# A transformer decoder block with a retrieval feed-forward: the expert gather with Z stationary, TensorE tables and sums, Silu, and token-ordered weights

## The chip, the cores and the metric

One core of a Trainium2 chip runs the whole program. The metric is the device time of one execution in microseconds (us), as the median of several runs. Lower is better. The engines are named as in the profile: PE is TensorE, PEld its loading of weights, DVE is VectorE, ACT is ScalarE, POOL is GpSimd, SP is SyncE, which here only issues DMAs.

## The reference

Eight sequences of 128 tokens with 256 features go through three sublayers, each followed by a residual sum and a layer norm: a gated scan, a WKV recurrence against a second input, and a feed-forward that looks experts up. The change is in the third one.

```python
x = layernorm(x + gated_scan(x, W, b))
x = layernorm(x + wkv(time_decay, time_first, x, ctx))

# the feed-forward; silu(v) = v * sigmoid(v)
h = silu(x @ W_up.T + b_up)                  # 1024 wide
h = h @ W_down.T + b_down                    # 128 wide
q = (h @ W_q.T) in 2 halves x 8 heads x 64
sim = q . keys                               # 45 keys a head and half
scores, idx = top_k(sim, 8)                  # per half
all_scores = sx[:, None] + sy[None, :]       # 64 pairs a head
sc, pk = top_k(all_scores, 8)
indices = (ix * 45 + iy)[pk]                 # one of 2048 experts
z = silu((h . down_embed[indices]) * softmax(sc))
out = sum(z * up_embed[indices])             # over 8 heads x 8 picks
x = layernorm(x + out)
```

## The kernel before

Tokens are worked through in four groups of 256: two sequences (`PAR` = 2) of `T` = 128 tokens. A pair index t stands for token t of both sequences. Each token has 64 picks (`SLOTS`: 8 heads by 8), so a pair has 128, one per partition or column. An expert number is split into a row a (`NROW` = 128) and a column b (`NB` = 16).

Nothing is gathered from memory. For every token, Z = down_embed . h is computed for all 2048 experts (`z`, line 1086) and kept as three bf16 parts in `Z3`, whose sum is the f32 value (`z` on ACT, line 508). A token's 64 values are then picked with one-hot matrices:

- `rows` (line 296) sends the row numbers of all picks through memory, broadcast over the partitions, into `oh_row`; `row` on DVE (line 846) compares them with the partition number. That gives a one-hot of 128 rows by 128 picks for each pair, in four quarters of 32 pairs.
- `gather` on PE (line 1123) multiplies: the one-hot of 64 picks is stationary, the 16 columns of Z of that token are moving, three parts are summed, and the two sequences use two halves of the columns. 768 matmuls a group, in four quarters. The result is, for each pick, the 16 values of its row.
- `gather` on DVE (line 851) multiplies with the one-hot of the columns, `oh_col`, which `col` (line 833) makes; `gather_sum` (line 861) adds the 16.
- `weigh` (lines 532 and 866) applies softmax and silu; silu is written as a tanh with two DVE operations. The weights are split into three bf16 parts `w3`, and `wcols` (line 878) spreads them over the columns.
- `spread` on PE (line 1139) brings the weights back to the row order with the turned one-hots (`turn_rows`, line 309, by DMA): 32-column stationary weights, four column tiles, 128 moving columns, eight eighths of 48 matmuls. ACT copies each into `AT` (line 543), PE turns it (`turn`, line 1157), ACT copies it into `A` (line 547). `outp` (line 1167) multiplies `A` by `up_embed`.

The groups overlap. `one_round(experts, mixers, ahead)`, written out by hand for each engine (lines 324, 394, 555, 909, 1188), does gather to output for one group, the up projection to the choice of experts for the next, and the two mixers for the one after. There are three rounds, a prologue, and the last group's experts alone at the end. Within an engine the order is that of the code. Between engines there are semaphores. `wkv3` is the WKV's end, which gives `y`, the input of the second layer norm (`mean` 1, `var` 1); `up` on PE waits for that norm (`s_ln`). Up's silu is two ACT instructions a chunk (lines 482 and 483) and a DVE multiply (line 757).

PSUM has eight banks. The gather uses banks 6, 7, 2 and 1, up the ring 3, 4, 6 and 7, spread banks 2 and 1, the turns bank 0.

## Time and profile before

| | us |
|---|---|
| median of three runs | 463.93 (463.69 to 464.58) |
| profiled execution, whole | 459.82 |
| profiled execution, span of the trace | 457.7 |
| PE busy | 348.2 (76%) |
| PEld busy | 291.8 (64%) |
| DVE busy | 299.4 (65%) |
| ACT busy | 198.6 (43%) |
| POOL busy | 38.3 (8%) |

The profile is one execution. Its span is 2.1 us shorter than the time of that execution, and that time is 4.1 us below the median of the three runs, so times from rows are first set against 459.82. A busy PE is not PE at its peak, because matmuls overlap and because the granted clock changes: "PEclk" of a stretch is 1.00 at 2.4 GHz and 0.50 at 1.2 GHz. f32 matmuls leave two records each in the trace, bf16 matmuls and transposes one. "issue" in brackets is time in which the engine waited for nothing that the profile shows; an arrow names what ended an idle time.

### The profile page before, as it was taken

To read this page: it belongs to the slowest core of one execution; us is meant where nothing else is said; L and a number is where in the kernel's file an instruction comes from. 1 tells how busy PE (TensorE), PEld (TensorE's weight loads), DVE (VectorE), ACT (ScalarE), POOL (GpSimd) and SP (SyncE) were. 2 spreads that over 40 slices of the span, in tenths; PEclk is the share of its full clock that TensorE was granted. 3 is DMA by queue.
4 is the path that set the end of the run, shared out by engine and by line. 5 is a ranking of instruction groups with operands and counts; after the bars stand their busy time and mean duration, and the time that the engine had idled before them with its cause. 6 is when DMAs were issued, how large, how long until landed. Compare 5 with 4: busy or idle time off the path is not lost.

```text
span 457.7 us, 12825 instructions
## 1 busy us (share of the span) xinstructions
PE 348.2 (76%) x5582; PEld 291.8 (64%) x5592; DVE 299.4 (65%) x949; ACT 198.6 (43%) x357; POOL 38.3 (8%) x38
## 2 busy tenths in 40 slices
PE   2501695764599887996898879968988799894775
PEld 2301473544498666885896768867976688893664
DVE  1297228997954889879637898798368943537101
ACT  1350353692014289770214787712055765302720
POOL 7023000005100000051000000320000000000000
PEclk9855598695557999997569999975599799755999
DMA  8800000019808200189155000892280009909000
GB/s 257 310 0 27 19 2 1 1 69 347 186 4 137 48 3 2 49 335 195 52 99 87 4 1 4 364 157 58 41 147 4 1 15 369 197 4 180 9 1 23
DMA packets 75783, 43.61 MB, mean 95 GB/s; under 512 B 68944, under 2 KB 72528, under 8 KB 73424
## 3 DMA queue, kind: packets, MB, share of 16 engines
q1 hardware_dynamic: 74672, 41.21, 35.3%
q0 software_dynamic: 480, 1.57, 1.1%
q8 instruction: 44, 0.72, 0.6%
q14 instruction: 11, 0.09, 0.1%
q10 hardware_dynamic: 576, 0.01, 0.1%
HBM read 24.83 MB, written 1.18 MB: 57 GB/s over the span
## 4 chain that ended last, share of the span: by engine, by line
PE 51%; DVE 25%; ACT 14%; issue 6%; DMA 3%; SPq 0%; DVEq 0%; ACTq 0%
PE bank L1012 35%; PE bank L1183 9%; ACT A L547 5%; PE bank L1164 4%; DVE oh_row L849 3%; DVE scr L748 3%; DVE bb L741 2%; DVE wcol L883 2%; ACT scr L482 2%; DMA wa<-attn_WT 1%; ACT scr L483 1%; DMA oh_row<-a_scratch 1%; PE bank L1102 1%; DVE scr L757 1%; DVE rstd L683 1%
## 5 line engine op out<-in xcount | busy, mean ns | idle before, releaser
L1012 PEld LDWEIGHTS bank<-Z,oh_row 128*64 128x64 bf16 x3072 | 79.7, 149 | 17.8 <-issue 17.8
L1012 PE MATMUL bank<-Z,oh_row 128*64 128x16 bf16 x3072 | 81.5, 204 | 11.7 <-issue 7.8
L514 ACT CAST Z<-bank 128x512 bf16<-128x512 f32 x96 | 50.5, 596 | 23.4 <-PE bank L1012 18.3
L1183 PE MATMUL bank<-ue,A 128*128 128x256 f32 x256 | 59.3, 379 | 0.2
L1183 PEld LDWEIGHTS bank<-ue,A 128*128 128x128 f32 x256 | 48.3, 190 | 8.3
L1012 PE MATMUL bank<-y,mean_w 128*128 128x256 f32 x32 | 13.3, 556 | 38.7 <-DVE y L751 31.2
L547 ACT COPY A<-bank 128x512 f32<-128x512 f32 x32 | 35.3, 1104 | 11.1 <-PE bank L1164 11.1
L1012 PE MATMUL bank<-aa,wup 128*128 128x256 f32 x128 | 37.4, 463 | 3.2 <-DVE aa L685 3.2
L1012 PE MATMUL bank<-hT,deT 128*128 128x256 f32 x128 | 36.4, 410 | 2.7 <-ACT Z L514 2.6
L1012 PEld LDWEIGHTS bank<-aa,wup 128*128 128x128 f32 x128 | 30.2, 239 | 9.6 <-issue 3.9
L883 DVE TENSOR_TENSOR wcol<-oh_col,w 64x1536 bf16<-64x1536 bf16 x32 | 30.4, 950 | 7.5 <-PE bank L1012 7.3
L1012 PEld LDWEIGHTS bank<-y,mean_w 128*128 128x128 f32 x32 | 7.6, 263 | 41.8 <-issue 36.2
L482 ACT ACTIVATE scr<-bank,bup_half 128x256 f32<-128x256 f32 x32 | 15.5, 484 | 42.3 <-PE bank L1012 42.2
L1012 PEld LDWEIGHTS bank<-hT,deT 128*128 128x128 f32 x128 | 31.7, 305 | 2.7 <-issue 1.4
L849 DVE TENSOR_SCALAR oh_row<-oh_row,row_id 128x4096 bf16<-128x4096 bf16 x16 | 23.8, 1512 | 13.0 <-DMA oh_row<-a_scratch 13.0
L1164 PE MATMUL bank<-ident,AT 128*128 128x128 f32 x128 | 21.6, 295 | 9.0 <-ACT A L547 8.3
L388 POOL TENSOR_TENSOR scr<-scr,vT 128x512 f32<-128x512 f32 x4 | 7.8, 1958 | 237.4 <-ACT scr L469 237.4
L757 DVE SCALAR_TENSOR_TENSOR scr<-scr 128x512 f32<-128x512 f32 x16 | 11.1, 692 | 22.3 <-ACT scr L483 22.0
L543 ACT COPY AT<-bank 128x512 f32<-128x512 f32 x32 | 19.0, 602 | 12.2 <-PE bank L1012 12.2
L772 DVE FIND_INDEX8 sidx<-sval,bank 128x8 uint32<-128x45 f32 x128 | 23.1, 203 | 0.0
L1012 PE MATMUL bank<-xT,wa 128*128 128x256 f32 x64 | 16.6, 418 | 8.5 <-DMA wa<-attn_WT 8.5
L1012 PE MATMUL bank<-sq,mean_w 128*128 128x256 f32 x32 | 14.7, 607 | 10.7 <-ACT sq L447 10.7
(135 smaller groups left out, 540.5 us busy)
## 6 DMA issues: line engine op xcount, KB each, us to landing
oh_row<-a_scratch SPq DMA_DIRECT2D x16, 1024.0 KB, 7.5
ue<-up_embed SPq DMA_DIRECT2D x1, 2048.0 KB, 10.6
wup<-W_upT SPq DMA_DIRECT2D x1, 1024.0 KB, 8.8
deT<-down_embed_T SPq DMA_DIRECT2D x1, 1024.0 KB, 6.7
out<-AT SPq DMA_DIRECT2D x4, 256.0 KB, 3.3
xT<-xT_in POOLq DMA_DIRECT2D x3, 256.0 KB, 4.0
vT<-ctxT_in POOLq DMA_DIRECT2D x3, 256.0 KB, 3.8
wa<-attn_WT SPq DMA_DIRECT2D x1, 512.0 KB, 6.7
```

What stands on the lines that cost most here:

```text
L482: nc.scalar.activation(hz[:, c, :], ps, ACT.Identity, bias=bup_half[:, c:c + 1], scale=0.5)
L514: nc.scalar.copy(Z3[:, part, 2 * n:2 * n + 2, :].rearrange("p b t -> p (b t)"), ps_ring[n % 4][:, :]).then_inc(s_zpart[part], 1)
L543: nc.scalar.copy(AT[:, n % 2, :], ps_pair[n % 2][:, :]).then_inc(s_at, 1)
L547: nc.scalar.copy(A[:, :, :, n * BANKP:(n + 1) * BANKP].rearrange("p r b t -> p t r b"), ps_turn[:, :].rearrange("p (t r b) -> p t r b", t= ...
L748: wkv_step(g, nc.vector.reciprocal(den, den))
L757: nc.vector.scalar_tensor_tensor(h1[:, c, :], h1[:, c, :], 1.0, hz[:, c, :], ALU.add, ALU.mult).then_inc(s_h1, 1)
L772: last = nc.vector.max_index(sidx[:, r, hf, h, :], sval[:, r, hf, h, :], ps[:, h * NK:(h + 1) * NK])
L849: nc.vector.tensor_scalar(o, o, row_id[:, 0:1], None, ALU.is_equal).then_inc(s_ohr, 1)
L883: last = nc.vector.tensor_tensor(wcol[rows, n % 2, :, r * NB:(r + 1) * NB, :], oh_col[rows, :, c].unsqueeze(1).broadcast_to([SLOTS, 3, NB, ...
L1012: return nc.tensor.matmul(out_, lhsT, rhs, start=start, stop=stop)
L1164: last = nc.tensor.transpose(ps_turn[:, q * P:(q + 1) * P], AT[:, n % 2, q * P:(q + 1) * P], ident[:, :])
L1183: last = nc.tensor.matmul(ps_out[r][:, 0:D], A[:, r, b, :], ue[:, b, :], start=False, stop=b == NB - 1, skip_group_check=True)
```

## The change

It has these parts.

- **Gather turned round.** Z is stationary, 32 columns (two sequences by 16) of one pair; the whole one-hot of the pair, 128 picks, is moving. Four pairs use four column tiles (`TILES`). Eight eighths of 48 matmuls instead of four quarters of 192. `Z3` is stored so that the 32 columns of a pair lie 32 elements apart; ACT's `z` writes it in runs of 32.
- **Column table.** The result now has the 32 columns on partitions and the picks along the free dimension, so the one-hot of the column is made there: `table` on PE spreads the (negated) column numbers `b16` of four pairs over the partitions, `lane_columns` on ACT copies them to `b_at`, and `gather` on DVE compares with the partition's number `col_id` and multiplies in one instruction.
- **Sums by PE.** `gather_sum` is a matmul of that product (f32, 128 columns stationary) with `tile_of`, four columns; it also brings the result back to picks on partitions.
- **Silu** is an ACT function, for up and for `weigh`; the multiplies on DVE and `hz` are gone. `weigh` works in two halves of the tokens.
- **Token-ordered weights.** `A` is stored token by token: ACT's copy writes contiguously, `outp` loads its stationary weights with a stride of 32 f32 elements.
- **Order.** DVE's `wkv3`, rows 2 and 3 and `col` move from the end of a round to the next round's beginning, between the gathers. ACT's `wkv1` stands one `z_step` earlier. ACT does the `lane_columns` in front of `mean` 1 and `var` 1, and both `weigh` halves in front of up. PE's `mean` 1 comes after gathers 0 to 3, `var` 1 after gathers 4 and 5.
- Banks: gather 3, 6, 2, 1; table 4, 7; the sums bank 0. Constants are made by POOL at the start.

```diff
-        Z3 = sb("Z3", [P, 3, NB, GT], BF16)
+        Z3 = sb("Z3", [P, 3, NQ, NB * PAR, QP], BF16)
-        A_own = sb("A", [P, NB, PAR, T], F32)
-        A = A_own[:, :, :, :].rearrange("p b r t -> p r b t")
+        A_own = sb("A", [P, T, PAR, NB], F32)
+        A = A_own[:, :, :, :].rearrange("p t r b -> p r b t")
+        Z_in = [Z3[:, part].rearrange("p q c t -> p c q t") for part in range(3)]
+        Z_of = [Z3[:, part] for part in range(3)]
...
@@ ACT @@
-                    nc.scalar.activation(hz[:, c, :], ps, ACT.Identity, bias=bup_half[:, c:c + 1], scale=0.5)
-                    last = nc.scalar.activation(h1[:, c, :], ps, ACT.Tanh, bias=bup_half[:, c:c + 1], scale=0.5)
-                last.then_inc(s_act_h, 1)
+                    last = nc.scalar.activation(h1[:, c, :], ps, ACT.Silu, bias=bup[:, c:c + 1])
+                last.then_inc(s_h1, 1)
...
-                nc.scalar.copy(Z3[:, part, 2 * n:2 * n + 2, :].rearrange("p b t -> p (b t)"),
-                               ps_ring[n % 4][:, :]).then_inc(s_zpart[part], 1)
+                nc.scalar.copy(Z_in[part][:, 4 * n:4 * n + 4],
+                               ps_ring[n % 4][:, :].rearrange("p (c q t) -> p c q t", c=4, t=QP)).then_inc(s_zpart[part], 1)
...
+            def lane_columns(g, n):
+                act.wait_ge(s_table, g * NBANK + n + 1)
+                if n >= 2:
+                    act.wait_ge(s_gused, g * NBANK + n - 1)
+                nc.scalar.copy(b_at[:, n % 2], ps_table[n % 2][:, :].rearrange("p (q s) -> p q s", s=P)).then_inc(s_b_at, 1)
...
             def one_round(experts, mixers, ahead):
+                for n in range(6):
+                    lane_columns(experts, n)
                 mean(mixers, 1)
+                lane_columns(experts, 6)
+                lane_columns(experts, 7)
                 var(mixers, 1)
-                up(mixers, 0)
-                weigh(experts)
-                for n in range(1, 4):
+                weigh(experts, 0)
+                weigh(experts, 1)
+                for n in range(4):
                     up(mixers, n)
...
@@ DVE @@
             def gather(g, n):
-                dve.wait_ge(s_g, g * NQ + n + 1 + BASE)
+                dve.wait_ge(s_g, g * NBANK + n + 1 + BASE)
+                dve.wait_ge(s_b_at, g * NBANK + n + 1)
                 if n >= 2:
-                    dve.wait_ge(s_gsum, g * NQ + n - 1)
-                nc.vector.tensor_tensor(
-                    zsel[n % 2], ps_gather[n][:, :].rearrange("p (t b) -> p t b", b=NB),
-                    oh_col[:, :, n * QP:(n + 1) * QP].rearrange("p b t -> p t b"), ALU.mult).then_inc(s_gused, 1)
+                    dve.wait_ge(s_gsum, g * NBANK + n - 1)
+                nc.vector.scalar_tensor_tensor(
+                    zsel[n % 2], b_at[:, n % 2], col_id[:, 0:1],
+                    ps_gather[n % 4][:, :].rearrange("p (q s) -> p q s", s=P), ALU.is_equal, ALU.mult).then_inc(s_gused, 1)
...
             def one_round(experts, mixers, ahead):
                 gather(experts, 0)
+                gather(experts, 1)
+                wkv3(mixers)
+                row(experts, 2)
+                row(experts, 3)
+                gather(experts, 2)
+                gather(experts, 3)
                 mean(mixers, 1)
-                gather_sum(experts, 0)
-                gather(experts, 1)
-                gather_sum(experts, 1)
+                gather(experts, 4)
+                gather(experts, 5)
+                weigh1(experts, 0)
                 var(mixers, 1)
-                gather(experts, 2)
-                gather_sum(experts, 2)
-                gather(experts, 3)
-                gather_sum(experts, 3)
-                up(mixers, 0)
-                weigh(experts)
-                up(mixers, 1)
-                up(mixers, 2)
+                gather(experts, 6)
+                gather(experts, 7)
+                col(experts)
+                weigh2(experts, 0)
                 wcols(experts, 0)
-                up(mixers, 3)
+                weigh1(experts, 1)
+                weigh2(experts, 1)
                 wcols(experts, 1)
...
@@ PE @@
-                pe.wait_ge(s_ohr, g * NQ + n + 1)
-                for i in range(QP):
-                    t = n * QP + i
+                if n >= 4:
+                    pe.wait_ge(s_gused, g * NBANK + n - 3)
+                if n % 2 == 0:
+                    pe.wait_ge(s_ohr, g * NQ + n // 2 + 1)
+                for q in range(QUADS):
                     for part in range(3):
-                        for r, rows in enumerate(half_rows):
-                            last = mm(ps_gather[n][rows, i * NB:(i + 1) * NB], oh_row[:, t, rows],
-                                      Z_of[part][:, t, r, :], part == 0, part == 2)
+                        for j in range(TILES):
+                            t = (n * QUADS + q) * TILES + j
+                            last = mm(ps_gather[n % 4][j * PAR * NB:(j + 1) * PAR * NB, q * P:(q + 1) * P],
+                                      Z_of[part][:, t // QP, :, t % QP], oh_row[:, t, :], part == 0, part == 2)
                 last.then_inc(s_g, 1)
+            def table(g, n):
...
+                for q in range(QUADS):
+                    t = (n * QUADS + q) * TILES
+                    block, u = slice(t // BLOCK * BLOCK, (t // BLOCK + 1) * BLOCK), t % BLOCK
+                    last = mm(ps_table[n % 2][:, q * P:(q + 1) * P],
+                              neg_pick[block, u:u + TILES, :].rearrange("p j c -> p (j c)"), b16[block, :], True, True)
+                last.then_inc(s_table, 1)
+            def gather_sum(g, n):
...
+                for q in range(QUADS):
+                    t = (n * QUADS + q) * TILES
+                    last = mm(ps_zs[:, t:t + TILES], zsel[n % 2][:, q, :], tile_of[:, :], True, True)
+                last.then_inc(s_gsum, 1)
...
             def one_round(experts, mixers, ahead):
+                table(experts, 0)
+                table(experts, 1)
                 gather(experts, 0)
-                mean(mixers, 1)
                 gather(experts, 1)
-                var(mixers, 1)
+                table(experts, 2)
+                table(experts, 3)
                 gather(experts, 2)
                 gather(experts, 3)
+                gather_sum(experts, 0)
+                gather_sum(experts, 1)
+                mean(mixers, 1)
+                for n in range(4, 6):
+                    table(experts, n)
+                    gather(experts, n)
+                    gather_sum(experts, n - 2)
+                var(mixers, 1)
+                for n in range(6, 8):
+                    table(experts, n)
+                    gather(experts, n)
+                    gather_sum(experts, n - 2)
+                gather_sum(experts, 6)
+                gather_sum(experts, 7)
                 for j in range(4):
                     up(mixers, j)
```

In the last group DVE does rows 2 and 3, `col`, gathers 0 to 5, both parts of the first `weigh` half, gathers 6 and 7, `wcols` 0, the second half and the other `wcols`; ACT does all eight `lane_columns` and then both `weigh` halves; PE does table, gather and the sum of two eighths before in turn.

## Rows read from the trace of the kernel before

**Rows 1.** The page: the chain that ended last, shares by engine.

```profile
PE 51%; DVE 25%; ACT 14%; issue 6%; DMA 3%; SPq 0%; DVEq 0%; ACTq 0%
```

**Rows 2.** Timeline of PE, second round: start us, us, engine, line, operation, idle before.

```profile
204.76 3.48 PE L1012 MATMUL bank<-Z,oh_row 128*64 128x16 bf16 x167
...
212.55 2.04 PE L1012 MATMUL bank<-y,mean_w 128*128 128x256 f32 x4 [2.18 <-DVE y L751]
...
223.28 10.41 PE L1012 MATMUL bank<-Z,oh_row 128*64 128x16 bf16 x384
233.63 9.27 PE L1012 MATMUL bank<-aa,wup 128*128 128x256 f32 x32
...
246.53 1.13 PE L1012 MATMUL bank<-scr,wdn 128*128 128x256 f32 x4 [1.04 <-DVE scr L757]
248.23 2.69 PE L1012 MATMUL bank<-score_w,hT 128*128 128x360 f32 x8 [0.56 <-ACT hT L490]
```

**Rows 3.** Windows: length, busy us by engine, PEclk, DMA share, GB/s.

```profile
204.80:209.00 4.20, 3.44 (x168) 3.31 (x167) 4.13 (x4) 0.22 (x1) 0.35 (x1) 1.00 1.11 118
223.30:233.60 10.30, 10.30 (x385) 10.30 (x384) 4.18 (x4) 1.96 (x3) 0.00 (x0) 0.50 0.02 5
424.00:436.00 12.00, 8.38 (x263) 6.67 (x261) 1.91 (x2) 9.08 (x11) 0.00 (x0) 1.00 0.01 3
```

**Rows 4.** Timeline of DVE, end of the first round and start of the second.

```profile
197.79 0.69 DVE L737 TENSOR_TENSOR scr<-scr,vT 128x512 f32<-128x512 f32 x1 [2.70 <-ACT scr L467]
...
201.92 4.32 DVE L849 TENSOR_SCALAR oh_row<-oh_row,row_id 128x4096 bf16<-128x4096 bf16 x2
...
211.71 0.69 DVE L751 TENSOR_TENSOR y<-scr,x 128x512 f32<-128x512 f32 x1
212.32 2.48 DVE L849 TENSOR_SCALAR oh_row<-oh_row,row_id 128x4096 bf16<-128x4096 bf16 x2
214.72 1.43 DVE L840 TENSOR_TENSOR oh_col<-bT,iota_b 128x512 bf16<-128x512 bf16 x4
...
218.84 1.02 DVE L857 TENSOR_TENSOR zsel<-bank,oh_col 128x512 f32<-128x512 f32 x1
```

**Rows 5.** Timeline of PE: spread and turn, second and third round.

```profile
259.06 1.01 PE L1012 MATMUL bank<-oh_rowT,wcol 128*32 128x128 bf16 x48
260.36 0.63 PE L1164 MATMUL bank<-ident,AT 128*128 128x128 f32 x4 [0.29 <-ACT A L547]
...
358.31 1.51 PE L1012 MATMUL bank<-oh_row,wcol 128*32 128x128 bf16 x48 [2.37 <-issue]
359.75 1.11 PE L1164 MATMUL bank<-ident,AT 128*128 128x128 f32 x4
```

**Rows 6.** Timeline of PE, last group: the first two spreads, and the start of outp.

```profile
418.43 2.78 PE L1012 MATMUL bank<-oh_rowT,wcol 128*32 128x128 bf16 x96 [6.04 <-DVE wcol L883]
...
437.82 1.16 PE L1179 MATMUL bank<-ident,x2keep 128*128 128x128 f32 x8 [1.10 <-ACT A L547]
```

**Rows 7.** Groups by shape: operation xcount | busy, mean ns | idle before.

```profile
L547 ACT COPY A<-bank 128x512 f32<-128x512 f32 x32 | 35.3, 1104 | 11.1 <-PE bank L1164 11.1
L543 ACT COPY AT<-bank 128x512 f32<-128x512 f32 x32 | 19.0, 602 | 12.2 <-PE bank L1012 12.2
L514 ACT CAST Z<-bank 128x512 bf16<-128x512 f32 x96 | 50.5, 596 | 23.4 <-PE bank L1012 18.3 <-remote 3.3 <-PE bank L1102 1.6
L676 DVE TENSOR_TENSOR aa<-y,bank 128x512 f32<-128x512 f32 x4 | 2.8, 689 | 2.2 <-PE bank L1012 2.2
L857 DVE TENSOR_TENSOR zsel<-bank,oh_col 128x512 f32<-128x512 f32 x8 | 8.2, 1025 | 10.5 <-PE bank L1012 10.4
L883 DVE TENSOR_TENSOR wcol<-oh_col,w 64x1536 bf16<-64x1536 bf16 x32 | 30.4, 950 | 7.5 <-PE bank L1012 7.3
```

**Rows 8.** Windows of one tile alone (deT, then ue): PE, PEld, PEclk, DMA.

```profile
184.00:200.00 16.00, 5.33 (x20) 4.80 (x20) 1.00 0.46 179
184.00:200.00 16.00, 9.93 (x44) 8.03 (x43) 1.00 0.46 179
```

171 lines of the change are left out of this document (105 added, 66 removed).

## Prediction

> **What bounds the kernel now.** The first view is the chain of work that ended last: half of it is TensorE, a quarter VectorE (DVE) and a seventh ScalarE (ACT) [rows 1]. So no engine is the bound everywhere, and the time has to be read stage by stage. I therefore laid the middle one of the three overlapped rounds (experts of group 1, mixers of group 2) out in order of time, TensorE first [rows 2]. The reader is to see four things. The two last gather quarters run from 223.28 to 233.63 without a gap, 384 matmuls at 27 ns. The up projection cannot start before they end. `down` ends at 247.66, held in its last four matmuls by DVE's half of the silu. And TensorE waits for `y` at 212.55.
>
> The granted clock is the second view [rows 3]. It is full (2.4 GHz) when the gather starts and 0.50 (1.2 GHz) while the gather streams its 16-column matmuls, although TensorE is busy the whole time. Up then begins at half clock: its 32 records take 9.27 us [rows 2]. In the stretch of `spread` and `turn`, whose matmuls stream 128 columns, the clock is 1.00 with TensorE busy only 8.4 us of 12 [rows 3].
>
> The third view is DVE's order [rows 4]: rows 0 and 1, `wkv3` (6.15 us, from the end of those rows at 206.24 to the end of `y` at 212.40), rows 2 and 3, `col`, the output's statistics and norm, and only then the first gather multiply, at 218.84, 14 us after TensorE began to gather.
>
> **The prices.** Per group the gather's 768 matmuls become 384 of the shape of `spread` (32-column bf16 weights, four column tiles, 128 columns streamed). Eight eighths of 48 at 1.01 us each at full clock, 1.51 at half [rows 5], are 8.1 us where 768 at 27 ns were 20.8. That saves 12.7 us of TensorE. What is added:
> - `table`, four bf16 matmuls of 128 by 128 columns per eighth. No row shows one. The nearest is `turn`, four transposes of 128 by 128, 0.63 at full clock and 1.11 at half [rows 5]. The lower end is four of the 48 spread matmuls, 0.1. I take 0.6, nearest in weights and columns.
> - `gather_sum`, four f32 matmuls with 128-column weights and four streamed columns, each of which leaves two records. The upper end is the `x2keep` group of eight records with 128 columns, 1.16 [rows 6]; the lower is half of a `turn`, 0.3. I take 0.7. Together these two add 10.4 us, so on TensorE alone the gather gets only 2 us shorter; what counts is which of it lies on the path.
> - Eight `lane_columns` copies of PSUM on ACT at 0.60 [rows 7], 4.8 us, beside TensorE's gathers except the last.
> - DVE's `gather`: eight 512-column operations from PSUM. Their nearest row is `mean`'s subtraction, 0.69; the old multiply took 1.03 because it read `oh_col` turned [rows 7]. I take 0.69; 1.03 is the upper end, 2.7 us a group more. The sums leave DVE.
>
> Silu takes away one of two activations for each up chunk and all four DVE multiplies. Whether its table also serves the Tanh of `attn` no row shows. If not, a table load is added in each round; the end of `attn` is followed by DVE's `best`, which does not need it, so I count nothing, and up to 1.3 a round if that cover is missing. The two copies into `b16` stand before DVE's wait for ACT's exponential: nothing, or 0.5 a round. POOL's new constants fall into its idle time before the first `wkv3`: nothing. The DMA transposes of quarters 2 and 3 are released earlier, and the row DMAs wait for the same things as before.
>
> `A` is turned round too: its copy now writes contiguously. The strided copy takes 1.10, the contiguous one of `AT` 0.60 [rows 7]. But `spread` 6 waits for `wcols` 3 on DVE, so in a round only the three copies behind it count. Part of them is covered by TensorE: 0.8 of 1.5.
>
> In return `outp` loads `A` with a stride of 128 bytes. The weights of `z` have a stride of 64 bytes: 4.80 us for 20 loads, 240 ns, where `outp`'s contiguous ones take 8.03 for 43, 187 [rows 8]. Behind 256 streamed columns this hardly shows, a few ns in 216 ns a record; I count 0.25 us for the 64 records of a group, 1.0 in all, and the whole 53 ns as the other end.
>
> The Trainium skill ("SBUF — State Buffer", section on the DMA port swizzle) states that SBUF is read in lines of 16 bytes and that each access that crosses to a new line pays a penalty. That speaks against this change, which strides both `A` and, as weights, `Z`. The trace agrees as to the load (240 against 187 ns) but not yet as to the time; by the rule alone the sum would lose up to 13.6 us.
>
> A `spread` eighth that stands alone between `turn`s takes 1.51 at half clock [rows 5], two together 2.78 [rows 6], 1.39 each. So coming back from another shape costs 0.12, and this is already in the 1.01. The Trainium skill ("TensorEngine Tiling (Array Packing)", Key Properties) says that changing the tiling mode drains TensorE. That speaks against `table`, `gather` and `gather_sum` in turn; the trace agrees, with 0.12 as its price.
>
> **Round two, step by step, on the clock of rows 2.** TensorE ends `outp` at 204.76 - 0.8 = 204.0. ACT's exponentials of `wkv1` now stand one step earlier, so DVE's idle of 2.70 [rows 4] goes and rows 0 and 1 are done before that. Then come statistics and norm, which need `outp`'s end and about 2.2 of the 2.7 us before 218.84: DVE's gather 0 starts at 206.2. Gathers 0 and 1 take 1.4, `wkv3` 6.15: `y` at 213.75, later than before by 1.35. Rows 2 and 3 take 2.48 [rows 4], gathers 2 and 3 1.4, the subtraction 0.7: 218.3.
> TensorE meanwhile: four tables and four gathers, 6.4, and two sums to 211.8; idle for 2 us; `mean` from 213.75, taken at half clock like the 2.04 of rows 2, to 215.8; table 4 and gather 4 2.1; sum 2 0.7; table 5, gather 5, sum 3 2.3: 220.9. `var` 1.1: 222.0. Now the new wait: ACT does the square root only after `lane_columns` 6 and 7. So table 6, gather 6, sum 4 and table 7 (2.9) come first, 224.9, then the copy 0.6 and the root 0.5: 226.1. DVE, idle behind this with gathers 6 and 7 queued, does reciprocal and product in 2.45 and gathers 6 and 7 in 1.4: 230.0. The last sum ends at 230.8, and up starts there instead of 233.63.
> ACT's up is queued behind `weigh` of the second half, which DVE gives only after `col` (1.43), the first `weigh2` (1.0) and `wcols` 0 (two at 0.95 [rows 7]): 235. With up at half clock first, again 9.27, its last chunk ends at 240.0, so this wait is covered; at full clock it would be late next. Last silu 0.9, `down`'s last sixteen records to 243.7. Before: 247.66. **Gain 4.0**, the 0.8 included.
>
> Round three is alike, 4.0. In round one `y` is later by 1.2 and TensorE comes out of an idle stretch at half clock: up starts about when it did, and only the silu's 2.0 is left.
>
> **The last group.** `outp` of round three ends at 390.2. DVE then does statistics and norm, rows 2 and 3 and `col` before gather 0: 396.3. Then TensorE is dense, eighth by eighth at 2.3, until gather 7 at 408.7. ACT: copy 7, a table load, the silu, 409.9; DVE: `weigh2`, gathers 6 and 7, `wcols` 0, 414.2, and `wcols` 1 at 417.7. Before, `spread` 0 and 1 began at 418.43 [rows 6] and ran 2.78. Now they are done by 417.7, and `spread` 2 is 4.5 earlier. The remaining steps go at TensorE's 1.6 instead of some 1.95 (six, 2.1), and two `A` copies at the very end give 0.9. Gain 7.5.
>
> Sum: 2.0 + 4.0 + 4.0 + 7.5 - 1.0 = 16.5. The profiled execution took 459.8 (span 457.7 and 2.1 around it) and would take 443.3. The median of the runs shown lies 4.1 above the profiled one; keeping that distance, **447.4**.
>
> **The rivals.**
> - The clock stays full through the whole round, and the small matmuls cost their lower ends: `mean` 1.0 and up 2.0 less, tables and sums on the path 1.5 less, 4.5 in each of three rounds: 434. For it: `spread` and `turn` keep 1.00 at 70% busy. Against: at 358.31 a wait of 2.4 us was enough for a half-clock `spread` [rows 5], and the new order has two waits of 2 us and more.
> - The strided weights show in full: 53 ns for 256 records, 12.6 more than counted: 460.
> - The gain only moves: the chain over `lane_columns` 7, square root and gathers 6 and 7 is some 4 us a round longer than I have it (DVE's gathers at their upper end, table loads, fetch gaps), and the last group alone gains: 457.
> - Slower: the gather still does not raise the clock. Then each eighth costs 1.51 + 1.11 + about 0.9, 28 us a group against 21. Up starts no earlier than now and 1.5 later in rounds two and three, 2 in round one; the last group loses in its gather what the `A` copies give: 469. It decides if the granted clock between `mean` and up reads 0.50 as it does now. Against it: in the last group `spread` began at half clock [rows 6] and went on at full [rows 3].
>
> **How the numbers follow.** Forecast 0.52, own range 441 to 454; full clock 0.20; strided weights 0.10; moved only 0.06; half clock 0.12. The range from 432 to 460 takes in all but the half clock and part of the strided weights. Differences under 0.2%, 0.9 us, can't be told from none. Faster by more: 0.52 + 0.20 + 0.06 + 0.06 = 0.84; within: 0.04, the strided weights at a slightly higher price; slower: 0.12.
>
> **What would show it.** Right: a gather eighth near 1.0 with clock 1.00; `A` copies near 0.6; `down` ending about 39 us after `outp`'s end of the round before instead of 43; DVE idle before its second reciprocal, released by ACT's square root. Wrong: a sum above 1.2, an `outp` record above 225 ns, a half clock between `mean` and up, or an ACT silu that still waits for `weigh` when up is done.

## The result: slower by 1.4%

The changed kernel took 471.19 us (469.98 to 472.30), the kernel before beside it 464.25 (463.69 to 466.92). The ratio is 1.0137 with a 95% interval of 1.0091 to 1.0184. The forecast was 447.4 with a range of 432 to 460. What came is the fourth rival, "the clock stays half between mean and up, 469", which had been given 0.12. Executions of one kernel fall into two states some per cent apart; all ratios here are of executions in the faster one, which leaves out two of e2's ten and two of e7's four.

The profiled execution of the changed kernel took 471.19 with a span of 469.4. The chain of work that ended last, by engine:

```profile
PE 66%; DVE 22%; issue 4%; ACT 4%; DMA 3%; SPq 0%; DVEq 0%; ACTq 0%
```

Beside [rows 1], ScalarE has gone from 14% to 4% and TensorE from 51% to 66%: the change did take work off ScalarE's part of the path, and put more on TensorE's. The timeline of TensorE in round two of the changed kernel (start us, us, engine, line, operation, idle before) answers [rows 2]:

```profile
208.62 1.79 PE L1041 MATMUL bank<-oh_row,Z 128*32 128x128 bf16 x96
...
213.83 1.05 PE L1041 MATMUL bank<-tile_of,scr 128*128 128x4 f32 x8
...
218.03 2.05 PE L1041 MATMUL bank<-y,mean_w 128*128 128x256 f32 x4 [2.25 <-DVE y L787]
220.01 0.60 PE L1041 MATMUL bank<-b,neg_pick 32*128 32x128 bf16 x4
220.54 1.51 PE L1041 MATMUL bank<-oh_row,Z 128*32 128x128 bf16 x48
221.98 1.87 PE L1041 MATMUL bank<-tile_of,scr 128*128 128x4 f32 x8
...
238.08 1.87 PE L1041 MATMUL bank<-tile_of,scr 128*128 128x4 f32 x8 [0.99 <-DVE scr L893]
...
241.51 9.60 PE L1041 MATMUL bank<-aa,wup 128*128 128x256 f32 x32
250.95 3.62 PE L1041 MATMUL bank<-scr,wdn 128*128 128x256 f32 x16
```

Read the same three shapes at two places. Before `y` is awaited, two gather eighths take 1.79 and a sum 1.05. Behind the `mean` one eighth takes 1.51 and a sum 1.87; an eighth of table, gather and sum takes 3.77 us there (from 220.01 to 223.79). `down` (250.95) now runs in one piece; the stop of 1.04 in [rows 2] is gone. The windows show the clock (length, busy us of PE, PEld, DVE, ACT and POOL, granted clock, DMA share, GB/s), the first ahead of the wait, the second from `mean` to up:

```profile
208.00:212.00 4.00, 4.00 (x178) 3.65 (x181) 3.38 (x9) 2.34 (x6) 0.00 (x0) 1.00 1.39 203
218.00:241.40 23.40, 22.38 (x264) 19.10 (x264) 12.13 (x21) 4.98 (x10) 2.24 (x2) 0.50 0.31 69
```

TensorE is busy for 22.4 of 23.4 us, at 0.50 (1.2 GHz) throughout. The chain of work names this stretch too: from 218.03 on it stays on TensorE's matmuls up to the wait of 0.99 (start us, us, what):

```profile
218.03 19.07 PE bank L1041 x248
```

The timeline of DVE, with the first gather, `y` and the second reciprocal, answers [rows 4]:

```profile
210.31 0.74 DVE L893 SCALAR_TENSOR_TENSOR scr<-b_at,col_id,bank 128x512 f32<-128x512 bf16 x1
...
217.19 0.69 DVE L787 TENSOR_TENSOR y<-scr,x 128x512 f32<-128x512 f32 x1
...
234.88 1.75 DVE L719 RECIPROCAL rstd<-rstd 128x256 f32<-128x256 f32 x1 [6.24 <-ACT rstd L474]
```

The groups by shape (count, busy us, mean ns of one, idle before) answer [rows 7] and price the sums:

```profile
L1041 PE MATMUL bank<-tile_of,scr 128*128 128x4 f32 x128 | 28.3, 343 | 7.1 <-DVE scr L893 7.1
...
L1041 PEld LDWEIGHTS bank<-tile_of,scr 128*128 128x128 f32 x128 | 26.9, 311 | 9.3 <-issue 5.1 <-DVE scr L893 4.1
L569 ACT COPY A<-bank 128x512 f32<-128x512 f32 x32 | 19.0, 594 | 5.7 <-PE bank L1225 5.7
```

The other half of the sums (from `AT`) is as large: 56 us of TensorE in all, for four streamed columns at a time.

Where the time went is easiest to see from one sim to the next, since the sims stand once in each round. Before, they start at 153.47, 248.23 [rows 2] and 343.05, after at 156.14, 255.13 and 354.12.

| stretch | before | forecast | after |
|---|---|---|---|
| start to the first sim | 153.47 | -2.0 | 156.14 (+2.7) |
| first to second | 94.76 | -4.0 | 98.99 (+4.2) |
| second to third | 94.82 | -4.0 | 98.99 (+4.2) |
| third to the end | 114.65 | -7.5, and +1.0 for `outp` over the four groups | 115.28 (+0.6) |

The four differences add up to 11.7 us, the medians differ by 6.9: the profiled execution of the kernel before (459.82) lies 4.4 below the median of its runs beside the changed kernel, and that of the changed kernel is at its median.

The last row holds both the gain and the loss: in the last group the sums run at half clock as well (first spread 31.9 us after the last `outp` of round three, 27.8 before [rows 6]), and the cheaper copies of `A` bring most of that back.

### The profile page after: what moved, and what is told of

It reads as the page before. It is cut to its first block, busy times and chain, and to the rows that moved or that the text cites. A ratio compares the mean times of both kernels' runs of the same rounds, so it can differ in the third digit from the quotient of the medians.

```text
span 469.4 us, 10629 instructions
## 1 busy us (share of the span) xinstructions
PE 378.2 (81%) x4440; PEld 321.2 (68%) x4440; DVE 285.5 (61%) x959; ACT 193.8 (41%) x361; POOL 43.1 (9%) x47
## 4 chain that ended last, share of the span: by engine, by line
PE 66%; DVE 22%; issue 4%; ACT 4%; DMA 3%; SPq 0%; DVEq 0%; ACTq 0%
PE bank L1041 48%; PE bank L1244 12%; DVE scr L784 3%; PE bank L1225 3%; PE bank L1135 2%; DVE sidx L801 2%; DMA oh_row<-a_scratch 1%; DMA wa<-attn_WT 1%; DVE sval L796 1%; DVE rstd L719 1%; DVE scr L893 1%; DVE y L733 1%; DVE scr L782 1%; PE bank L1240 1%; DVE wcol L915 1%
## 5 line engine op out<-in xcount | busy, mean ns | idle before, releaser
L1244 PEld LDWEIGHTS bank<-ue,A 128*128 128x128 f32 x256 | 58.9, 307 | 2.5
L577 ACT CAST b_at<-bank 128x512 bf16<-128x512 f32 x32 | 18.3, 585 | 85.4 <-PE bank L1041 44.6
L1041 PE MATMUL bank<-oh_row,Z 128*32 128x128 bf16 x1536 | 41.2, 282 | 7.1 <-DVE oh_row L885 4.0
L796 DVE MAX8 sval<-bank 128x8 f32<-128x45 f32 x128 | 15.0, 195 | 47.9 <-issue 47.7
L1041 PE MATMUL bank<-y,mean_w 128*128 128x256 f32 x32 | 13.6, 567 | 37.9 <-DVE y L787 27.1
L1041 PEld LDWEIGHTS bank<-oh_row,Z 128*32 128x32 bf16 x1536 | 35.3, 157 | 11.8 <-issue 11.2
L1041 PE MATMUL bank<-tile_of,scr 128*128 128x4 f32 x128 | 28.3, 343 | 7.1 <-DVE scr L893 7.1
L1041 PEld LDWEIGHTS bank<-tile_of,scr 128*128 128x128 f32 x128 | 26.9, 311 | 9.3 <-issue 5.1
L719 DVE RECIPROCAL rstd<-rstd 128x256 f32<-128x256 f32 x8 | 14.0, 1753 | 25.7 <-ACT rstd L474 25.6
L1041 PEld LDWEIGHTS bank<-tile_of,AT 128*128 128x128 f32 x128 | 27.1, 312 | 1.7 <-issue 1.7
L1041 PE MATMUL bank<-tile_of,AT 128*128 128x4 f32 x128 | 28.1, 343 | 0.0
L565 ACT COPY AT<-bank 128x512 f32<-128x512 f32 x32 | 18.5, 586 | 20.7 <-PE bank L1041 20.7
## 6 DMA issues: line engine op xcount, KB each, us to landing
ue<-up_embed SPq DMA_DIRECT2D x1, 2048.0 KB, 10.6
```

What stands on the lines that cost most here:

```text
L565: nc.scalar.copy(AT[:, n % 2, :], ps_pair[n % 2][:, :]).then_inc(s_at, 1)
L577: nc.scalar.copy(b_at[:, n % 2], ps_table[n % 2][:, :].rearrange("p (q s) -> p q s", s=P)).then_inc(s_b_at, 1)
L719: (first_step, mix_step)[n](g, nc.vector.reciprocal(rstd[:, :], rstd[:, :]))
L796: last = nc.vector.max(sval[:, r, hf, h, :], ps[:, h * NK:(h + 1) * NK])
L1041: return nc.tensor.matmul(out_, lhsT, rhs, start=start, stop=stop)
L1244: last = nc.tensor.matmul(ps_out[r][:, 0:D], A[:, r, b, :], ue[:, b, :], start=False, stop=b == NB - 1, skip_group_check=True)
```

## Experiments

All ratios are to the kernel before on the same chip, with 95% intervals. "On the scale of 464" means the ratio times 464.25.

The theory after the comparison: the wait of 2.25 us for `y` and the sums together put the clock down, and the sums, at 1.87 us in 3.77, keep it there until up. Rivals: the wait alone does it; or the new order of the round costs the time, whatever the clock does; or the other parts of the change (Silu, the order of `A`) do not bring what they were given.

### Is it the wait or the sums?

**e1** fills TensorE's waits with matmuls whose results are thrown away:

```diff
+                pe.wait_ge(s_slotT, experts + 1 + BASE)
+                warmers(ps_ln[:, :], 5)
                 gather_sum(experts, 0)
                 gather_sum(experts, 1)
+                warmers(ps_ln[:, :], 10)
                 mean(mixers, 1)
...
+                if n == 2:
+                    pe.wait_ge(s_slotT, GROUPS + BASE)
+                    warmers(ps_ln[:, :], 16)
                 gather_sum(GROUPS - 1, n - 2)
```

> The changed kernel with extra matmuls (512 columns of bf16, results thrown away) where TensorE waits: 5 ahead of the first sum, 10 ahead of the mean in each round, 16 ahead of the first sum of the last group. They take the place of idle time (about 1.1, 2.25 and 3.4 us). Theory (the sums themselves hold the clock down): the granted clock is 1.00 at the mean and falls to 0.50 again between the mean and up; a few eighths go at full clock, 2 to 5 us a group: 452 to 468. Rival (the waits drop the clock and the sums do no harm): 1.00 through to up, an eighth takes 2.25 us and not 3.77, six of them in a round, so 9 us a group and more with mean, var and up at full clock: about 430. Third reading (the extra matmuls count for nothing): 0.50 from the same point, 470 to 473.

Measured: 456.82 us, ratio 0.9886 (0.9800 to 0.9972), 459 on the scale of 464. Two windows of round two, and the timeline of TensorE between them:

```profile
215.70:225.00 9.30, 9.30 (x152) 7.44 (x150) 7.13 (x9) 1.79 (x4) 2.24 (x2) 1.00 0.45 121
225.00:239.00 14.00, 13.01 (x141) 11.31 (x142) 7.09 (x15) 3.18 (x6) 0.00 (x0) 0.50 0.40 74
```
```profile
224.14 1.19 PE L1041 MATMUL bank<-tile_of,AT 128*128 128x4 f32 x8
225.19 2.05 PE L1041 MATMUL bank<-sq,mean_w 128*128 128x256 f32 x4
```

The clock is 1.00 at the `mean` now, where it was 0.50 in the changed kernel. It falls at 225, in the middle of an unbroken run of tables, gathers and sums, and stays at 0.50 for 14 us and more. So the stretch with the sums falls to the half clock by itself, without a wait. What the wait adds, e1 does not show, since it puts fillers ahead of the sums 0 and 1 as well; and in the changed kernel the wait did not start the half clock. The windows of the changed kernel, over the sums 0 and 1 and over the wait behind them:

```profile
213.80:215.80 2.00, 1.98 (x24) 1.86 (x16) 2.00 (x1) 0.00 (x0) 0.00 (x0) 0.99 1.28 220
216.00:218.00 2.00, 0.00 (x0) 0.00 (x1) 1.93 (x4) 0.00 (x0) 0.00 (x0) 0.50 0.87 232
```

The clock fell as the last of the two sums ended, at the very start of the wait. Ahead of the sums, gather 3 had stood still for 0.96 us with nothing in the profile to wait for. In round one the clock fell at 113.4, behind a stop of 2.18 us in gather 3 and ahead of the sums; in the last group at 406.9, within a wait of 3.36 us for DVE. It is the same in all groups that the clock then stays at 0.50 through the eighths. Part of e1's gain is lost because the fillers stand ahead of the `mean`, which starts 11.6 us after the last `outp` where the changed kernel has 9.95, although `y` is done 1.8 us before it.

**e2** puts two such matmuls behind each sum from the third eighth on, besides.

> As the one before, and two more such matmuls behind each sum from the third eighth on (0.21 us each at full clock). Theory: with wide columns between the sums the clock stays 1.00 to up, an eighth takes 2.25 + 0.43 = 2.7 us and not 3.77: 6.5 us a round, with mean, var and up at full clock 10 us, last group 7: 430 to 440. Rival (waits alone): the clock stays 1.00 as well but the two matmuls are then only a cost of 0.43 x 6 against the run before: 2.6 us a group slower than it. If columns are not what counts: 0.50 all the same and 0.85 x 6 = 5 us a group more: 490.

Measured: 459.07 us, ratio 0.9966 (0.9919 to 1.0012), 463 on the scale of 464: as fast as the kernel before, and 23 above the range I had expected. Windows of round two, and the sum 6 (its profiled execution, 466.02, was the longest of ten, so its times are a rough guide):

```profile
217.00:234.00 17.00, 16.70 (x279) 13.26 (x282) 8.18 (x11) 4.34 (x8) 2.24 (x2) 0.96 0.16 48
234.00:241.00 7.00, 5.16 (x21) 4.15 (x21) 6.78 (x14) 0.64 (x3) 0.00 (x0) 0.59 1.10 203
```
```profile
236.21 1.87 PE L1041 MATMUL bank<-tile_of,scr 128*128 128x4 f32 x8 [1.83 <-DVE scr L893]
```

The clock did what the theory says: 0.96 through the same eighths, each at the 2.7 us I had worked out. The time did not follow. The fillers put off the `mean` to 13.3 us after `outp`, and at the end TensorE waits 1.83 us for DVE's gathers, which stand behind `var`; DVE itself had waited 4.36 us for ScalarE's square root, which stands behind the copy of table 7. With the clock up, these rows point to that chain, and so to the order of the round, as the next bound.

### What about the sums keeps the clock down?

**e3** makes the sums' operands bf16, **e5** keeps f32 and swaps the roles: `tile_of` becomes the weights, and the 512 columns of `zsel` are streamed. e5 leaves out bringing the sums back to their places.

```diff
-        tile_of = sb("tile_of", [P, TILES], F32)
+        tile_of = sb("tile_of", [P, TILES], BF16)
```

That is e3's, with `zsel` a view in bf16 as well. e5's:

```diff
-                for q in range(QUADS):
-                    t = (n * QUADS + q) * TILES
-                    last = mm(ps_zs[:, t:t + TILES], zsel[n % 2][:, q, :], tile_of[:, :], True, True)
+                last = mm(bank[0][0:TILES, :], tile_of[:, :], zsel[n % 2][:, :, :].rearrange("p q s -> p (q s)"), True, True)
```

> The changed kernel with the sums' two operands in bf16 (the sums lose digits). Theory (a sum is dear because its f32 weights of 128 columns are loaded for 4 columns streamed): a sum of 4 matmuls falls from 1.78 us at half clock to about a quarter, 0.45, so 10 us a group less, of which the wait for y and VectorE's own chain take back some: 435 to 455, whatever the clock does. Rival (the time of a sum is a fixed price of so many small matmuls): no change, 469 to 473.

> The changed kernel with the roles in the sums swapped: tile_of (4 columns, f32) is the weights, zsel's 512 columns of f32 are streamed, one matmul for an eighth. The same products, but the sums land as 4 rows in place of 128 rows of 4 columns and are not brought back, so the scores are wrong. Theory (few streamed columns and many weight loads hold the clock down, not f32): the streamed 512 columns raise the clock as up's do; a sum takes about 0.9 us at full clock (f32 in up: 256 columns in 0.22 to 0.25 us a record; here twice that and more) and 1.7 at half; the clock returns to 1.00 between the mean and up: 448 to 460. Rival (f32 work of any shape): 0.50 to up, 466 to 473.

Measured: e3 440.43 us, ratio 0.9558 (0.9486 to 0.9630), 444 on the scale of 464; e5 442.13 us, ratio 0.9539 (0.9458 to 0.9621), 443. e3 is within its range, e5 is 5 below the one of its theory. First the group of e3's sums by shape, then e5's timeline of round two and two windows of it, from the wait for `y` on:

```profile
L1041 PE MATMUL bank<-tile_of,scr 128*128 128x4 bf16 x64 | 4.1, 169 | 15.4 <-DVE scr L893 15.4
```
```profile
208.65 2.05 PE L1041 MATMUL bank<-y,mean_w 128*128 128x256 f32 x4 [3.55 <-DVE y L787]
...
218.83 1.02 PE L1041 MATMUL bank<-scr,tile_of 128*4 128x512 f32 x2
```
```profile
208.20:214.90 6.70, 6.25 (x66) 3.35 (x70) 5.01 (x7) 0.58 (x1) 2.24 (x2) 0.50 0.27 81
215.00:225.10 10.10, 7.70 (x164) 3.89 (x161) 4.99 (x8) 4.32 (x9) 0.00 (x0) 1.00 0.31 59
```

Here the two readings part. e5 does the same f32 products as the changed kernel and needs about the same TensorE time a sum as that does at full clock (0.95 against 0.91 to 1.05). Still it gains as much as e3, which makes a sum almost free (4.1 us of busy time where 28.3 were). The difference is the clock: e5 also waits for `y` (3.55 us), comes out of it at half clock as the changed kernel does, and is back at 1.00 before `var`; e3 is back at 218.7, behind `var`. The changed kernel stays at 0.50 for all of the 23 us from `mean` to up. So what keeps its clock down is neither f32 nor the wait: with the shape of the sums alone changed, it comes back. e5 changes two things in that shape, the columns streamed (512 for four times 4) and the weights loaded for them (4 columns for four times 128), and no run parts the two. That the clock would also have risen with fewer of the old sums was not tried by itself.

### What does the order of the round cost?

**e6** does the changed kernel's work in another order, **e7** the same with e3's bf16 sums.

```diff
         @block.vector
...
+                row(experts, 2)
                 wkv3(mixers)
-                row(experts, 2)
-                row(experts, 3)
...
                 mean(mixers, 1)
+                row(experts, 3)
         @block.tensor
...
-                mean(mixers, 1)
                 for n in range(4, 6):
                     table(experts, n)
                     gather(experts, n)
-                    gather_sum(experts, n - 2)
+                mean(mixers, 1)
+                gather_sum(experts, 2)
+                gather_sum(experts, 3)
...
         @block.scalar
...
                 mean(mixers, 1)
+                var(mixers, 1)
                 lane_columns(experts, 6)
                 lane_columns(experts, 7)
-                var(mixers, 1)
```

> The changed kernel in another order, with the same work: on VectorE only row 2 stands ahead of y's chain and row 3 behind the mean (in the last group the rows stand between the gathers and the column table behind them); on TensorE the gathers 4 and 5 run while y is awaited; on ScalarE the square root of var stands ahead of the copies 6 and 7. Theory (the f32 sums at half clock bound TensorE from the mean to up, the order only moves the waits): the idle 2.25 us before the mean and the wait of 6.24 us at the square root go, but TensorE has its 8 x 3.77 us at half clock still: 2 to 3 us a round, 3 in the last group: 458 to 463. Rival (the order is what costs): 5 us a round and 4 in the last group: about 452.

> As e6, with the sums' operands in bf16 as in e3 (the sums lose digits). In e3 the wait for y is 5.0 us, the square root waits 2.4 us behind two copies and the sums 6 and 7 wait 3.1 us behind it. Theory: with the sums cheap, VectorE's chain from the last outp over y, mean and var to up is the bound, and here the order does count: up 3 to 5 us earlier in each round, last group 3: 423 to 431 where e3 has 440. Rival (TensorE is the bound there too): 438 to 441.

Measured: e6 449.30 us, ratio 0.9687 (0.9620 to 0.9753), 450 on the scale of 464: a little under the rival's number, and 8 below the range of my theory. e7's two executions that can be compared took 425.96 and 427.77 us where before had 463.04: 0.922, 428 on the scale of 464 and within its theory's range; two are too few for an interval. The timeline of TensorE in e6, round two, and two windows of it:

```profile
215.20 2.08 PE L1045 MATMUL bank<-y,mean_w 128*128 128x256 f32 x4
217.07 1.20 PE L1045 MATMUL bank<-tile_of,scr 128*128 128x4 f32 x8
218.13 1.03 PE L1045 MATMUL bank<-tile_of,AT 128*128 128x4 f32 x8
...
225.26 1.87 PE L1045 MATMUL bank<-tile_of,scr 128*128 128x4 f32 x8 [0.53 <-DVE scr L893]
```
```profile
210.80:217.50 6.70, 6.70 (x114) 5.56 (x114) 4.11 (x6) 1.17 (x2) 1.47 (x2) 0.50 0.48 138
217.60:224.40 6.80, 6.80 (x138) 6.06 (x138) 5.35 (x7) 3.56 (x8) 0.00 (x0) 1.00 0.07 15
```

I had expected the clock to stay down in e6, and it does not. It falls at 210.8, again with the sums 0 and 1 and although there is no wait for `y` any more; but behind gathers 4 and 5 and the `mean`, now without sums between them, it comes back at 217.6, the sums 2 to 5 run at 1.03 to 1.20, and it falls again at 224.4, for the sums 6 and 7 and the first part of up. e6 also takes away the idle 2.25 before the `mean` and most of DVE's 6.24 at the square root (1.42 are left). So order and clock are not rivals here: the order sets the waits and also where the sums stand, and e6 changed both at once.

Waits can hold the clock down too. e7's sums are almost free, and still its clock is 0.50 for 20 us of round two, in which TensorE stops four times for DVE; e9 (below), the same with its waits filled, keeps 1.00 there:

```profile
206.00:226.40 20.40, 16.40 (x217) 12.45 (x210) 16.06 (x27) 5.63 (x13) 1.47 (x2) 0.50 0.65 123
199.00:221.00 22.00, 20.72 (x308) 15.05 (x307) 19.42 (x31) 7.42 (x17) 1.46 (x2) 1.00 0.73 147
```

### The parts that were meant to gain

**e4** is the kernel before with Silu and the order of `A` alone, **e10** with the order of `A` alone:

```diff
-        A_own = sb("A", [P, NB, PAR, T], F32)
-        A = A_own[:, :, :, :].rearrange("p b r t -> p r b t")
+        A_own = sb("A", [P, T, PAR, NB], F32)
+        A = A_own[:, :, :, :].rearrange("p t r b -> p r b t")
```

and e4 besides

```diff
-                    nc.scalar.activation(hz[:, c, :], ps, ACT.Identity, bias=bup_half[:, c:c + 1], scale=0.5)
-                    last = nc.scalar.activation(h1[:, c, :], ps, ACT.Tanh, bias=bup_half[:, c:c + 1], scale=0.5)
+                    last = nc.scalar.activation(h1[:, c, :], ps, ACT.Silu, bias=bup[:, c:c + 1])
```

with DVE's multiplies for up gone and Silu in the weighing as well.

> The kernel before with two parts of the change alone: Silu in up and in the weighing, and the weights A in token order (contiguous copies, strided outp). No turned gather, no table, no sums on TensorE. By my steps: down's wait for VectorE's half of up goes (4.0 us in each round, on VectorE's stream as well), the A copies 1.10 to 0.60 (1 to 2 us a round), outp 0.5 dearer: 464 - 3 x 4.5 - 2 = 447 to 453. If the order of the round is what matters: 460 to 464.

> The kernel before with the weights A in token order alone: 32 copies of ScalarE a group fall from 1.10 to 0.60 us in the shape of one contiguous copy (8 of them), and outp loads strided weights (0.307 against 0.190 us a load, 64 records in 14.4 against 13.8). By my steps the turn becomes bound by TensorE (1.55 us an eighth where before has 1.95) for six eighths, about 2 us a round and 3 in the last group, less 0.5 for outp in each of four groups: 464 - 3 x 1.5 - 2.5 = 455 to 459 on the scale on which before is 464, a ratio of 0.981 to 0.99. Rival (the spread's next wait, for VectorE's weighted columns, takes the gain back, as the spread 6 does in the changed kernel): ratio 0.995 to 1.002.

Measured: e4 455.43 us, ratio 0.9894 (0.9814 to 0.9973), 459 on the scale of 464; e10 459.33 us, ratio 0.9968 (0.9927 to 1.0009). e10 is within its rival's range, e4 just below its own rival's (460 to 464) and far from its theory's. e10's copies are as cheap as I had them, and its first `mean` of the next group shows where that goes (groups by shape, then TensorE's timeline of round two, then of the last group):

```profile
L547 ACT COPY A<-bank 128x512 f32<-128x512 f32 x32 | 19.1, 597 | 5.7 <-PE bank L1164 5.7
```
```profile
264.96 1.66 PE L1012 MATMUL bank<-y,mean_w 128*128 128x256 f32 x4 [1.81 <-DVE y L699]
```
```profile
436.71 14.53 PE L1183 MATMUL bank<-ue,A 128*128 128x256 f32 x64
```

and e4's up and sim of round two:

```profile
230.74 9.73 PE L994 MATMUL bank<-aa,wup 128*128 128x256 f32 x32
244.49 2.69 PE L994 MATMUL bank<-score_w,hT 128*128 128x360 f32 x8 [0.56 <-ACT hT L486]
```

The turns run at 1.54 us an eighth where they ran at some 1.95, and then TensorE waits 1.81 us for DVE's `y` of the next group; in the kernel before that `mean` starts at 265.04. The gain of a round is gone there. Only the last group, which has no next one, keeps it: 112.85 us from the third sim to the end against 114.65, although the last `outp` is 0.55 dearer (14.53 for 64 records, 13.98 before). In e4 `down` has no stop any more and the sim comes 13.75 us after up's start, 14.60 before: 0.85 a round is what Silu's end of `down` is worth.

### A version that beats both

**e8** has e6's order and e5's streamed sums, f32 throughout, and brings the sums to their places: four eighths land in 32 rows each of one bank, ScalarE copies the bank, four matmuls of 16 columns a half put the scores on the tokens. **e9** is e7 with its waits filled, **e11** is e8 with its waits filled.

```diff
-        ps_zs = bank[0][:, 0:T]
+        ps_zrow = bank[0]
+        ps_zs = bank[5][:, 0:T]
...
+                k = n % 4
+                last = mm(ps_zrow[k * PAR * NB:(k + 1) * PAR * NB, :], tile_of[:, :],
+                          zsel[n % 2][:, :, :].rearrange("p q s -> p (q s)"), True, True)
...
+            def score_back(g, half_of):
...
+                for q in range(QUADS):
+                    last = mm(out_[:, q], zrow[:, q * P:(q + 1) * P], pick, True, True)
```

> The order of e6 with f32 sums of streamed columns as in e5, now brought back to their places: four eighths land in 32 rows each of one bank, ScalarE copies it (0.59 us), and four matmuls of 16 columns put the 64 scores of a half on the tokens; nothing is left out and no digit is lost. Theory (the clock is held down by few streamed columns): 1.00 for most of the stretch from the mean to up, up at 7.9 us as in e5 where e6 has 10.1; the way back is beside other work in a round (0.9 us in up), in the last group it is on the path for some 2 us: 3 to 4 us a round less than e6: 437 to 443 where before has 463. Rival (VectorE's chain over y, mean and var bounds by now): as e6, 447 to 451.

> e7 with matmuls of 512 columns of bf16, thrown away, where its TensorE waits: 4 behind the sums 0 and 1, 6 ahead of the mean, 8 behind the sums 2 and 3, 8 behind the sums 4 and 5. In e7 the clock falls at 206 of round two and is 0.50 until up is half done. Theory (the clock is worth its price where TensorE is on the path: mean and var 2.05 each where 1.03 is possible, up 9.67 where e5 has 7.9): clock 1.00 through to up's end, 3 to 4 us a round: 418 to 423 where e7 has 430. Rival (the filled stretch is bounded by VectorE, and the fillers stand in front of the mean, var and up as often as they help): 429 to 435.

> e8 with thrown-away matmuls of 512 columns of bf16 where its TensorE waits: 4 behind the sums 0 and 1, 4 ahead of the mean (there e8 waits 2.64 us for y and its clock falls from 1.00 at 205 to 0.50 until 209), 2 behind the sums 2 and 3, 4 behind the sums 4 and 5. Theory (a wait of 2.6 us costs the clock, and the clock costs the mean and the sums behind it 1 us each): clock 1.00 right through, mean 1.03 for 2.05, 1.5 to 2.5 us a round: 417 to 421 where e8 has 425. Rival (VectorE's chain from y to var sets up's start, and up runs at full clock already): 424 to 427.

Measured: e8 424.87 us, ratio 0.9235 (0.9169 to 0.9302), 429 on the scale of 464, where I had expected 437 to 443; e9 417.27 us, ratio 0.9063 (0.9004 to 0.9122), the theory's number and 1.7% below e7; e11 424.80 us, ratio 0.9189 (0.9132 to 0.9246), which cannot be told from e8, so there the rival held. Two windows of e8 in round two, from behind the sums 2 and 3 to up and over up; then its timeline of TensorE at the sums 0 and 1; then e9's at up:

```profile
209.80:217.30 7.50, 6.76 (x120) 4.01 (x120) 6.00 (x10) 3.45 (x7) 0.00 (x0) 1.00 0.44 82
217.40:225.30 7.90, 7.90 (x42) 7.03 (x42) 6.13 (x15) 3.24 (x8) 0.00 (x0) 1.00 1.02 189
```
```profile
199.12 0.59 PE L1063 MATMUL bank<-scr,tile_of 128*32 128x512 f32 x1
199.14 0.59 PE L1063 MATMUL bank<-AT,tile_of 128*32 128x512 f32 x1
199.55 0.59 PE L1063 MATMUL bank<-scr,tile_of 128*32 128x512 f32 x1
199.57 0.59 PE L1063 MATMUL bank<-AT,tile_of 128*32 128x512 f32 x1
```
```profile
214.06 7.17 PE L1045 MATMUL bank<-aa,wup 128*128 128x256 f32 x32
```

One reason why e8 beat its expectation is in the rows: two sums that land in different 32-row strips run side by side. The next operation starts at 200.09, 0.97 us after the first of the two, where e5's pair takes 1.87 (from 203.23 to 205.10). The Trainium skill ("TensorEngine Tiling (Array Packing)", Key Properties) says that different tiles can execute at the same time; these rows agree. How much of the difference this makes was not tried: no run has e8's order with the sums in one strip. Up runs at full clock from its first record in e9 (7.17 for 32) where the changed kernel needs 9.60.

e8 is also the kernel in which a wait is seen to lower the clock. It waits 2.64 us for `y` and the clock falls within that wait; e11, with fillers there, keeps 1.00 from the first table to up (two windows of e8, one of e11). But e11 has no gain in time that can be measured, which fits its rival, that VectorE's chain sets up's start.

```profile
203.20:205.50 2.30, 0.00 (x0) 0.00 (x0) 2.23 (x3) 0.00 (x0) 0.00 (x0) 1.00 0.59 165
205.60:209.00 3.40, 3.21 (x8) 1.37 (x8) 2.49 (x5) 1.57 (x4) 1.47 (x2) 0.50 0.42 127
```
```profile
198.30:220.00 21.70, 20.58 (x460) 12.72 (x462) 19.58 (x28) 8.16 (x17) 1.47 (x2) 1.00 0.77 157
```

The stretches of round two, from the timeline of TensorE of each (us):

| kernel | last `outp` to `mean` | `mean` to up | up to sim | sim to sim |
|---|---|---|---|---|
| before | 7.8 | 21.1 | 14.6 | 94.8 |
| changed | 9.95 | 23.5 | 13.6 | 99.0 |
| e1, waits filled | 11.6 | 19.6 | 14.2 | 97.9 |
| e3, bf16 sums | 9.95 | 14.9 | 12.7 | 89.5 |
| e5, roles swapped | 9.9 | 18.5 | 11.9 | 91.4 |
| e6, reordered | 12.7 | 13.5 | 14.1 | 92.1 |
| e7, both | 11.1 | 12.2 | 13.7 | 88.9 |
| e8, exact | 11.1 | 11.6 | 12.1 | 86.7 |
| e9, bf16, filled | 11.6 | 9.8 | 11.2 | 83.6 |
| e11, exact, filled | 11.1 | 10.6 | 12.1 | 86.1 |

e8 keeps every part of the change but its order, sums in f32, and takes 7.6% less than the kernel before. e9 is faster by another 2% and pays for it with scores rounded to bf16 ahead of the sum.

## Why the prediction was wrong, step by step

**Up to the `mean`, the order of the steps and what each waits for: right.** DVE's gather 0 starts 2.2 us behind the last `outp` (208.1), as worked out; `y` is done 9.8 us behind it, forecast 9.75; TensorE waits 2.25 us there, forecast 2; DVE waits for ScalarE's square root. `down` runs through.

**The step that failed is the one from `mean` to up: the clock at which its eighths run.** The sum had 17.05 us for it (213.75 to 230.8); it took 23.48 (218.03 to 241.51). These 6.4 us are most of the round's miss of 8.2, a gain of 4.0 forecast and a loss of 4.2 measured; another 1.4 lie ahead of `outp`'s end, where the gain of the `A` copies did not arrive and `outp` is 0.55 dearer. Of the eighths behind the `mean`, I let all but the first go at full clock, 2.3 us each; at the 0.50 that was granted one took 3.77. Along the path, eighths 4 and 5 took 7.5 us where the sum had 5.1; `var` 2.0 for 1.1; from table 6 to table 7 4.35 for 2.9; ScalarE's copy and root and DVE's reciprocal and product 3.5 for 3.65; and from DVE's gather 6 to up, with two sums of 1.87 in it, 4.2 for 2.25. At full clock the price of an eighth was right, by luck: table 0.32, gather 0.94, sum 0.99 in e1 (from 220.61 to 222.86), 2.25 together, where I had 0.6, 1.01 and 0.7; table and sum are mis-sized in opposite directions. That the shape of the sums keeps the clock down there is what e5 shows, which changes nothing else: 18.5 us for the same stretch, and 443 on the scale on which the changed kernel has 471.

**Why the clock was misjudged.** I had the row for it: [rows 3] shows 10.3 us of unbroken 16-column matmuls at 0.50. I read it as a property of the old gather, which the change removes, and then put the new gather beside `spread` and `turn`, which run at 1.00. The `gather_sum`, with four columns streamed, is in its shape nearer to the old gather than to `spread`, and I had priced it (0.7) without asking at which clock it and its neighbours would run. The evidence I set against the rival, a `spread` that rose from 0.50 to 1.00 in the last group, was of an eighth without sums; in e3, where the sums nearly vanish, the clock does come back in the middle of the round (218.7), behind two eighths and `var`.

**The fourth rival: right in place and mechanism; that its number fits is partly luck.** Its point of decision, the granted clock between `mean` and up, reads 0.50. Its 3.5 us an eighth were 3.77. It had up 1.5 later in rounds two and three and 2 in round one, 5 in all; from one sim to the next the rows show 2.7, 4.2 and 4.2 lost, 11.1. Its 469 comes near 471.19 because the profiled execution of the kernel before, from which the rows are, was 4.1 faster than the median that the 469 started from. "The last group loses in its gather what the `A` copies give" is what the last stretch shows (+0.6). It deserved more than 0.12. The full-clock rival (434) was out by the same token; but it named what is there to be had, and e8 and e9 got below it.

**Silu: mis-sized.** The 4.0 us of a round were to come in `down` and from an earlier up. By e4 the end of `down` is worth 0.85, and the earlier up did not come. There are 21 table loads in the whole kernel, 20 before; round two has four in both.

**The order of `A`: half right.** The copy fell to 594 ns (forecast 0.60) and the turns went to 1.55 an eighth. But the 0.8 a round that I counted do not arrive. e10 gives nothing that can be measured, since the next wait, for `y` of the next group, takes it. The last group's part is real, 1.8 with the dearer `outp` in it.

**Strided weights in `outp`: inside the bounds, twice what I took.** 0.55 us for 64 records, that is 9 ns a record; I counted 4 and had 53 as the other end. A record takes 227 ns, just above the 225 that I had named as a sign of being wrong. The load itself takes 307 ns where 187 were [rows 8]. The Trainium skill's rule on 16-byte lines ("SBUF — State Buffer", section on the DMA port swizzle) agrees as to the load and not as to the time: 120 ns more a load are 9 ns more a record behind 256 streamed columns.

**The DVE gather** took 0.744 us, between the ends (0.69 and 1.03), near the one taken.

**The drain between tiling modes** is small, as forecast: in e1 an eighth's gather between a table and a sum takes 0.94 from its start to the sum's, where two eighths together take 1.73 (208.62 to 210.35 in the changed kernel), so about 0.08 for standing alone; I had 0.12. Whether that is a drain or only the end of a series, the rows do not tell. The rule that spoke against the change was not what hurt it.

**What stays open.** How many of the four-column sums the clock would bear in a stretch was not tried, nor whether their streamed columns or their weight loads count. In most of these kernels TensorE stops for 0.2 to 3.3 us in the middle of a gather of round two with nothing in the profile to wait for ("issue"); in the changed kernel this is 0.96 us ahead of the sums with which the clock falls, and its cause was not looked into. e8's `mean` still comes 11.1 us behind `outp`, 3.3 later than in the kernel before: DVE's statistics, norm, two gathers and a row stand ahead of `y`.

## What to carry to other kernels

When a step is put on TensorE, ask at which clock the whole stretch will run with it, and find the nearest stretch in the profile by the shape of its matmuls and not by what the step is for: a busy engine at 0.50 was in the rows of the kernel before. Then read where the clock falls against where the waits stand; here it fell with the sums ahead of the wait, not within it. If a reduction can be written with the few columns as weights and the many as the stream, try it so (e5), and put its results in different strips so that two run at once (e8). And a wait can cost the clock besides its own time (e7, e8), so fill it with work that is due anyway (e6) before filling it with work that is not: that paid in e9 and not in e11.

## What the hardware showed that was not expected

- TensorE busy for 22.38 of 23.40 us at a granted clock of 0.50 in the changed kernel, from gathers of 128 columns and sums of 4 in turn; with sums of 512 columns (e5) the clock is back at 1.00 from 215 to 225. The Trainium skill ("TensorE: Matmul & The Clock Gate", section "HAM oscillation") tells of waits for data as what lowers the clock. The traces agree in e8, where it falls within the wait of 2.64 us, and show another way in e1, where it fell at 225 with TensorE busy for 9.30 of the 9.30 us before.
- Loads of 128 weight columns: 102 ns in bf16 (e3's sums), 191 in f32 (e8's way back), 307 in f32 for `outp`'s strided ones, 311 for the sums, which spend most of their time at half clock. The Trainium skill ("TensorE: Matmul & The Clock Gate", section "LDWEIGHTS (loading the stationary operand)") gives the time of a load as its columns divided by 1.2, which is an estimate of 107 ns for 128 columns. The bf16 row agrees, the f32 rows don't.
- Two f32 sums of 512 columns in different 32-row strips (e8) take 0.97 us together, 1.87 one after the other in the same rows (e5).
